# A state-space mixer with routed experts on one core: the direct term, the first tiles' state products and the closing rows are placed elsewhere

## The edit

The direct term becomes a function `own_tokens(t)`, called behind `sources(t)`, so in the `mid` of the tile before; the last tile's stands inside `sources`, behind the first slot's product. `Y` has three buffers instead of two. A batch row's first tile (0 and 8) has no product with the state, no scaling and adding of it and no zeroed S1; S is copied from its bank. Of the closing rows, `fin` 0 stands ahead of the last tile's `mid`, `fin` 2 is done by GpSimd behind that `mid`, and `fin` 1 stays on VectorE. An expert unit that holds only a `fy` goes ahead of `mid`.

```diff
+Y_RING = 3
-              ("sum", LAST + 3): [*(("fin", g, 0) for g in range(FIN)), *(("last", LAST + c, 0) for c in range(FIN))],
+              ("norm", LAST + 2): [("fin", 0, 0)],
+              ("mid", LAST + 3): [("fin", FIN - 1, 0)],
+              ("sum", LAST + 3): [*(("fin", g, 0) for g in range(1, FIN - 1)), *(("last", LAST + c, 0) for c in range(FIN))],
...
-    for unit in units[:1]:
+    early_units = [unit for n, unit in enumerate(units) if n == 0 or unit[0][0] == "fy" and len(unit) == 1]
+    for unit in early_units:
         steps += unit
...
                     scaled(j)
+                    if j == 0 and t == TILES - 1:
+                        own_tokens(t)
...
+            def own_tokens(t):
+                par, q = t % 2, t // GT
+                pool.wait_ge(a_moved, a_of("turn", t))
+                if t >= Y_RING:
+                    pool.wait_ge(a_moved, a_of("tail", t - Y_RING))
+                x = XBC[q % 2][:, 0:HB, cols_of(t)]
+                # the four operations of the direct term, as before
...
-                if kind == "head" and t == 0:
+                if kind == "turn" and t == 0:
                     sources(0)
+                    own_tokens(0)
...
+                if kind == "fin" and t == FIN - 1:
+                    # waits as on VectorE
+                    nc.gpsimd.tensor_tensor(out=ZG[t], in0=ZO[t], in1=ZG[t], op=ALU.mult).then_inc(fin_chain[t], 1)
+                    pool.wait_ge(fin_chain[t], 1)
+                    nc.gpsimd.tensor_tensor(out=ZX[t], in0=ZX[t], in1=ZG[t], op=ALU.add).then_inc(fin_made[t], 1)
...
                 if kind == "mid":
-                    # direct term of t; zero S1 where u == 0
+                    if u > 0:
+                        # S1 from S, as before
                     if t + 1 < TILES:
                         sources(t + 1)
+                        if t + 1 < TILES - 1:
+                            own_tokens(t + 1)
...
# VectorE, mid
-                    scale(OFF)
+                    if t % TB:
+                        scale(OFF)
...
+                    if t % TB:
+                        tt(y_of(t), y_of(t), z, ALU.add).then_inc(d_moved, 1)
...
+                        tt(S, bank_of_d(new)[:, :], S1, ALU.add).then_inc(d_moved, 1)
+                    else:
+                        nc.vector.tensor_copy(S, bank_of_d(new)[:, :]).then_inc(d_moved, 1)
...
-                if kind == "fin":
+                if kind == "fin" and t < FIN - 1:
```

More of the change, by code:

```diff
@@ L191, in tile_steps @@
     steps += conv * (not early)
-    for unit in units[1:]:
-        steps += unit
+    for unit in units:
+        steps += unit * (unit not in early_units)
     steps += [("tail", t - 1, 0)] * (u > 0)
@@ L211, in schedule @@
         out.append((kind, t, i, a, d))
-        a, d = a + CHUNKS[kind][0], d + CHUNKS[kind][1]
+        a, d = a + CHUNKS[kind][0], d + CHUNKS[kind][1] - (kind == "mid" and t % TB == 0)
     return out, place, a, d
@@ L311, in mixer_moe_kernel @@
         DAR = [part(2 * HEADS) for _ in range(2)]
-        Y = [part(DIN).rearrange("p (b t) -> p b t", b=HB) for _ in range(2)]
+        Y = [part(DIN).rearrange("p (b t) -> p b t", b=HB) for _ in range(Y_RING)]
         SQ = part(DIN).rearrange("p (b t) -> p b t", b=HB)
@@ L391, in mixer_moe_kernel @@
         o_scaled = sem("o_scaled")
-        fin_chain, fin_made, last_chain, last_made = sems("fin_chain fin_made last_chain last_made")
+        last_chain, last_made = sems("last_chain last_made")
+        fin_chain, fin_made = ([sem(f"fin_{n}{g}") for g in range(FIN)] for n in ("chain", "made"))
         block = ctx.enter_context(nc.Block())
@@ L404, in bit @@
             return ap.rearrange("p b (q o m) -> p b q o m", o=2, m=m)[:, :, :, value, :]
-        OFF, NEW = PAIRS, PAIRS + 1
+        OFF = PAIRS
         def bank_of_a(n):
@@ L420, in d_of, with y_of, scaled_of, news @@
             return AT[kind, t, 0][1] + j + 1
+        def y_of(t):
+            return Y[t % Y_RING]
+        def scaled_of(t, c):
+            return t * (PAIRS + 1) - (t + TB - 1) // TB + c + 1
+        def news(t):
+            return OFF + (t % TB > 0)
         def conv_of(q, i):
@@ L503, in store_fin @@
             def store_fin(g):
-                sp.wait_ge(fin_made, g + 1)
+                sp.wait_ge(fin_made[g], 1)
                 sp.dma_start(out_dram[:, g * GT:(g + 1) * GT, :], ZX[g]).then_inc(z_stored, 16)
@@ L630, in sources @@
                     scaled(j)
+                    if j == 0 and t == TILES - 1:
+                        own_tokens(t)
                 pool.wait_ge(e2_ready, 4 * t + 1)
                 scaled(SUF)
+            def own_tokens(t):
[4 more added lines that the diff above has]
+                x = XBC[q % 2][:, 0:HB, cols_of(t)]
+                nc.gpsimd.tensor_tensor(out=W1[par], in0=W1[par], in1=ET[t % 4][:, 0:HALF],
+                                        op=ALU.mult).then_inc(w1_ready, 1)
+                nc.gpsimd.tensor_tensor(
+                    out=y_of(t), in0=x, in1=ETS[par].unsqueeze(1).to_broadcast([P, HB, P]),
+                    op=ALU.mult).then_inc(yd_made, 1)
+                pool.wait_ge(w1_ready, t + 1)
+                if t > 0:
+                    pool.wait_ge(y0_ready, t)
+                nc.gpsimd.tensor_tensor(
+                    out=YN, in0=bit(x, 0, 0)[:, :, :, 0], in1=W1[par].unsqueeze(1).to_broadcast([P, HB, HALF]),
+                    op=ALU.mult).then_inc(yn_made, 1)
+                pool.wait_ge(yd_made, t + 1)
+                pool.wait_ge(yn_made, t + 1)
+                y = bit(y_of(t), 0, 1)[:, :, :, 0]
+                nc.gpsimd.tensor_tensor(out=y, in0=y, in1=YN, op=ALU.add).then_inc(y0_ready, 1)
             def carry(q):
@@ L664, in pool_step @@
                         in_=FY[par], in_offset=None).then_inc(g_scattered[par], 16)
+                if kind == "fin" and t == FIN - 1:
+                    pool.wait_ge(o_scaled, t + 1)
+                    pool.wait_ge(g_back[t], 16)
+                    pool.wait_ge(x_back[t], 16)
+                    nc.gpsimd.tensor_tensor(out=ZG[t], in0=ZO[t], in1=ZG[t], op=ALU.mult).then_inc(fin_chain[t], 1)
+                    pool.wait_ge(fin_chain[t], 1)
+                    nc.gpsimd.tensor_tensor(out=ZX[t], in0=ZX[t], in1=ZG[t], op=ALU.add).then_inc(fin_made[t], 1)
                 if kind == "rn":
@@ L670, in pool_step @@
                 if kind == "mid":
[L671 to L699, removed]
+                    u = t % TB
+                    if u > 0:
+                        pool.wait_ge(d_moved, d_of("mid", t - 1, news(t - 1)))
                         nc.gpsimd.tensor_tensor(
@@ L793, in act_step @@
                     if t > 3:
-                        act.wait_ge(s1_ready, t - 2)
+                        act.wait_ge(d_moved, d_of("mid", t - 3, news(t - 3)))
                         act.wait_ge(hg_ready, t - 2)
@@ L828, in act_step @@
                     if t > 1:
-                        act.wait_ge(d_moved, d_of("mid", t - 2, NEW))
+                        act.wait_ge(d_moved, d_of("mid", t - 2, news(t - 2)))
                     nc.scalar.activation(DT2[par].rearrange("p (r h) -> p r h", r=2),
@@ L851, in act_step @@
                         act.wait_ge(a_moved, a_of("tail", t - 1))
-                    nc.scalar.activation(SQ, Y[par], ACT.Square).then_inc(sq_made, 1)
+                    nc.scalar.activation(SQ, y_of(t), ACT.Square).then_inc(sq_made, 1)
                 if kind == "tail":
@@ L993, in pe_step @@
                         ins.then_inc(d_written, 1)
[L995 to L1007, removed]
+                    if u > 0:
+                        bank = bank_d(d + OFF)
+                        pe.wait_ge(d_moved, d_of("mid", t - 1, news(t - 1)))
+                        for blk in range(HB):
+                            ins = nc.tensor.matmul(bank[:, blk * P:(blk + 1) * P], lhsT=S[:, blk * P:(blk + 1) * P],
+                                                   rhs=XBC[q % 2][:, HB + 1, cols_of(t)], start=True, stop=True)
+                        ins.then_inc(d_written, 1)
+                    bank = bank_d(d + news(t))
                     pe.wait_ge(x_scaled, (t + 1) * XSLOTS)
@@ L1018, in pe_step @@
                     for blk in range(HB):
-                        nc.tensor.matmul(bank[:, 0:DM], lhsT=Y[par][:, blk, :], rhs=W_OUT[:, blk, :],
+                        nc.tensor.matmul(bank[:, 0:DM], lhsT=y_of(t)[:, blk, :], rhs=W_OUT[:, blk, :],
                                          start=(blk == 0), stop=(blk == HB - 1))
@@ L1226, in add @@
                         c, second = (lev - 1) // 2, lev % 2 == 0
-                        dve.wait_ge(p_chain, t * P_TILE + c + 1)
+                        dve.wait_ge(p_chain, scaled_of(t, c))
                         if second:
@@ L1235, in add @@
                         z = bank_of_d(d + c)[:, :].rearrange("p (b n) -> p b n", b=HB)[:, :, at:at + HALF]
-                        y = bit(Y[par], lev, 1)
```

(26 more changed lines are left out.)

## What the kernel has to compute

```python
# x: (2, 1024, 256); xn = layernorm(x)
proj = xn @ in_proj_w.T                  # gate (512), xBC (512 + 128 + 128), dt (64 heads)
xBC  = silu(causal_conv4(xBC) + conv_b)  # x, B, C
dt   = softplus(dt + dt_bias);  A = -exp(A_log)
# state-space scan: state h = exp(dt*A) h + dt * B x^T ;  y = C h + D * x
hg   = y * silu(gate)
s    = (hg * rsqrt(mean(hg*hg) + eps) * norm_w) @ out_proj_w.T
# top-1 of 8 experts
p, e = max(sigmoid(xn @ router_w))
g    = silu(p * ((silu(xn @ gate_w[e]) * (xn @ up_w[e])) @ down_w[e]))
out  = x + s * g
```

## Baseline

| what | before |
|---|---|
| median of 3 runs | 465.73 us (464.01 to 471.29) |
| the profiled execution's own time | 467.3 us |
| its span in the trace | 465.5 us |
| PE busy | 387.1 us (83%) |
| DVE busy | 309.5 us (66%) |
| POOL busy | 220.6 us (47%) |
| ACT busy | 191.8 us (41%) |
| granted PE clock, mean | 0.932 of full |
| HBM traffic | 174 GB/s over the span |

### One profiled run, no edit

The page is one execution under the profiler, slowest core; times in us unless marked ns, Lnnn a source line. Parts: engine busy times, 40 slices in busy tenths (PEclk is TensorE's granted clock), DMA queues, the critical chain, the costliest instruction groups (busy, mean ns, idle before and its releaser), DMA issues. The chain is left out here.

```text
span 465.5 us, 7191 instructions
## 1 busy us (share of the span) xinstructions
PE 387.1 (83%) x2312; PEld 318.1 (68%) x2312; DVE 309.5 (66%) x622; ACT 191.8 (41%) x474; POOL 220.6 (47%) x284
## 2 busy tenths in 40 slices
PE   0886876657999999797999996997999999998831
PEld 0664454527688888577789775876788899997620
DVE  5746937765765668788564858677556476585667
ACT  1236853161364444461455441451273532533510
POOL 3200378944450543709184706408264457748730
PEclk9998988786999999898999999997999999999965
DMA  8950035860456656343675726453574566967455
GB/s 277 300 137 0 35 128 170 252 208 17 156 193 186 196 213 201 109 105 125 214 216 208 224 87 197 126 177 116 196 231 161 163 222 185 327 192 253 133 182 180
DMA packets 56470, 81.41 MB, mean 175 GB/s; under 512 B 5136, under 2 KB 34832, under 8 KB 56304
## 3 DMA queue, kind: packets, MB, share of 16 engines
q1 hardware_dynamic: 54560, 75.82, 51.4%
q0 software_dynamic: 1872, 5.13, 2.9%
HBM read 64.37 MB, written 16.56 MB: 174 GB/s over the span
## 5 line engine op out<-in xcount | busy, mean ns | idle before, releaser
L1040 PEld LDWEIGHTS BANK<-ARENA 128*128 128x128 f32 x736 | 92.2, 205 | 23.8 <-issue 10.8
L1040 PE MATMUL BANK<-ARENA 128*128 128x128 f32 x736 | 93.3, 288 | 16.9 <-DVE ARENA L1095 8.9
L662 POOL DMA_INDIRECT gate_rows<-ARENA x23 | 22.8, 992 | 137.3 <-DVE ARENA L1284 84.2
L616 POOL TENSOR_TENSOR ARENA<-ARENA 128x512 f32<-128x512 f32 x64 | 84.4, 1329 | 3.8
L1173 DVE SCALAR_TENSOR_TENSOR ARENA<-BANK,CONVC,ARENA 128x511 f32<-128x511 f32 (+2 forms) x72 | 53.7, 748 | 41.4 <-ACT ARENA L721 22.0
L938 PE MATMUL BANK<-ARENA,W_MAIN 128*128 128x512 f32 x160 | 74.5, 612 | 0.0
L1095 DVE TENSOR_TENSOR ARENA<-ARENA,BANK 128x256 f32<-128x256 f32 (+1 forms) x112 | 50.7, 453 | 16.7 <-POOL ARENA L691 13.0
L938 PEld LDWEIGHTS BANK<-ARENA,W_MAIN 128*128 128x128 f32 x160 | 30.8, 199 | 34.9 <-issue 33.9
L990 PE MATMUL BANK<-ARENA 128*128 128x128 f32 x384 | 47.9, 281 | 6.8 <-POOL ARENA L616 6.1
L990 PEld LDWEIGHTS BANK<-ARENA 128*128 128x128 f32 x384 | 46.7, 196 | 9.0 <-issue 6.9
L1095 DVE TENSOR_TENSOR BANK<-BANK,ARENA 128x512 f32<-128x512 f32 x64 | 44.3, 692 | 6.2 <-ACT ARENA L885 6.2
(11 more groups left out here) (124 smaller groups left out, 625.2 us busy)
## 6 DMA issues: line engine op xcount, KB each, us to landing
ARENA<-source_rows SPq DMA_DIRECT2D x96, 144.0 KB, 3.2
ARENA<-in_w_gate SPq DMA_DIRECT2D x23, 512.0 KB, 4.1
ARENA<-in_w_up SPq DMA_DIRECT2D x23, 512.0 KB, 5.0
ARENA<-in_w_down SPq DMA_DIRECT2D x23, 512.0 KB, 6.2
source_rows<-ARENA SPq DMA_DIRECT2D x16, 288.0 KB, 4.0
ARENA<-in_x SPq DMA_DIRECT2D x8, 512.0 KB, 6.1
ARENA<-x_by_expert SPq DMA_DIRECT2D x23, 129.0 KB, 5.5
ARENA<-gate_rows SPq DMA_DIRECT2D x4, 512.0 KB, 5.6
```

Of the source, the lines that this page charges most:

```text
L616: nc.gpsimd.tensor_tensor(out=rows, in0=E2[par][:, slot, :].unsqueeze(1).to_broadcast([P, HD, HEADS]), in1=rows, op=ALU.mult).then_inc(x_s ...
L662: pool.indirect_dma_start(out=g_dram, out_offset=bass.IndirectOffsetOnAxis(ap=TOKENS[:, t:t + 1], axis=0), in_=FY[par], in_offset=None).th ...
L1040: ins = nc.tensor.matmul(bank[:, f * P:(f + 1) * P], lhsT=WEXP[:, slot, at:at + P], rhs=FXT[par][:, j, :], start=(j == 0), stop=(j == DK - 1))
```

## A guess before measuring

TensorE was taken to set the pace over most of the run, but to stand still where a tile's VectorE chain starts late; 5 + 4.5 + 1.5 + 6 = 17 us, 465.7 - 17 = 449 us, range 443 to 456 us.

## On the chip

The edit saved 3.9% of the run time.

The changed kernel took 448.07 us (median of 4 runs, 446.80 to 450.19) beside 466.30 us for the kernel before: a ratio of 0.9609 with a 95% interval of 0.9564 to 0.9654, so 18.2 us or 3.9% less.

The account below looks back on a forecast made before the run.

Parts of the forecast that it names:

- A tile's VectorE chain starts late behind the direct term, and TensorE stands behind it: GpSimd computes the direct term only after an expert's scatter; VectorE waits 13.0 us for GpSimd, TensorE 8.9 us for VectorE.
- Of TensorE's 8.9 us of waits behind VectorE most goes, taken as 5 us: Direct term a tile earlier removes most of these waits; counted as 5 us because VectorE's other work remains.
- The zeroed state and its product go, 4.5 us in tile 8 and 1.5 us in tile 0: Tile 8: TensorE's 3.71 us wait and 1.13 us multiplying, taken as 4.5 us; tile 0: about 1.5 us of VectorE work.
- The close gives about 6 us: Closing rows: 4.8 us leave VectorE's path at the end, and the last tile's chain starts only about 1.2 us earlier.
- The way to no gain: VectorE stalls at the moved closing pair until gate rows land, waits merely change engine; near 461 us, within 2% chance 0.12.

## Looking back

### Why the prediction was right in its total, and wrong in how it was made up

The prediction said 449 us (443 to 456); the kernel took 448.07 us, 0.9609 of the time before (0.9564 to 0.9654). The main cause is that GpSimd computes a tile's direct term one tile earlier. With that part alone the kernel before took 0.9688 of its time (about 14.5 us less), and with it put back the changed kernel rose from 0.9609 to 0.9894 (13.3 us). The total held by luck in its terms: one was far too small, another far too large, and the two errors made up for each other.

- **A tile's VectorE chain starts late behind the direct term, and TensorE stands behind it: right.** VectorE's waits for that term fell from 13.0 to 2.9 us, and TensorE's longest wait for VectorE at an expert's first products from 3.4 to 1.4 us.
- **Of TensorE's 8.9 us of waits behind VectorE most goes, taken as 5 us: the direct term was mis-sized.** It is worth 13 to 15 us in all, with the last tile's 2.9 us, of which the prediction had counted about 1.2 in its closing term. It counted TensorE's idle time and then discounted it. Left out were the matmuls behind a stall: behind tile 8, 32 of them took 6.57 us at a granted clock of 0.56 before, and 3.81 us at 1.00 after, so the wait that shrank by 2.0 us was worth 4.8 us. Left out as well was that GpSimd zeroes the state behind the direct term: with that term alone moved, TensorE's wait for the zeroed state in tile 8 fell from 3.71 to 0.62 us, and the time from tile 7's sum of squares on VectorE to tile 8's from 46.07 to 41.80 us.
- **The zeroed state and its product go, 4.5 us in tile 8 and 1.5 us in tile 0: right in kind, somewhat too large.** Left out alone they gave a ratio of 0.9917 (0.9878 to 0.9957), about 3.9 us, and beside the moved direct term about the same (0.9688 to 0.9600). The step gave the whole wait in tile 8 to the zeroed state, but the two parts overlap there: the time between the two sums of squares fell by 3.5 us with this part alone, by 4.3 us with the direct term alone, and by 6.3 us with both. In tile 0 the sum of squares came 0.7 us earlier, which shows nothing, as that start differs by 2.9 us among the traces of the eight kernels.
- **The close gives about 6 us: this step failed.** The new closing rows alone gave a ratio of 0.9976 (0.9952 to 0.9999), and with the old ones put back the changed kernel took 0.9600 (0.9559 to 0.9640) against 0.9609. The 4.8 us that leave VectorE behind the last tile are really there: 7.28 us of operations became 2.48. But the last tile's chain began 2.8 us later than with the old closing rows. The prediction took about 1.8 us for this (the last tile's wait of 2.96 us for its direct term, less the 1.2 us that it kept), and the 1.2 us that it kept are a gain of the direct term and not of the close. It looked for the cost in the right place: VectorE stood 3.32 us ahead of the first closing group and then ran it for 3.41 us before it came to the last tile's chain, and 2.5 of the 2.8 us arise there. The last expert result, moved ahead of tile 14's chain, also waited 4.10 us for a scatter, but that chain began only 0.3 us later than with the old rows (1.2 us counted from tile 12's sum of squares), as VectorE had to wait 2.72 us for ScalarE there anyway. Of the 1.9 us that were left, 1.2 went behind the last operation.
- **The way to no gain: VectorE stalls at the moved closing group, and the earlier direct term only turns waits for GpSimd into waits for VectorE.** The stall came, 3.32 us of it, and with the group's own 3.41 us it put off the last tile's chain by 2.5 us. The second half did not come: with the direct term alone moved, TensorE's waits for VectorE at an expert's first products fell from 8.9 to 4.9 us and the kernel gained 3.1%.
- The third row buffer, which the prediction did not judge, is not shown to matter: with the moved term and two buffers the kernel took 0.9655 of the time before, with three 0.9688, and the intervals overlap.

### What to carry to other kernels

When every engine walks one list of steps, a term that needs no late input should be computed ahead of the step at which its engine waits, not behind it; here an engine that was busy 47% of the span held the whole chain back because its short work stood behind a wait of 17.7 us. A stall of TensorE is priced by its idle time and by the slower matmuls that follow it, read from the rows of both traces. Work that is moved off an engine's end gains little if it lands on that engine's path elsewhere: here 4.8 us left the end, and the group that was moved forward began 3.3 us after VectorE was free for it and put off the last tile's chain by 2.5 us. And a wait in one engine's order costs only what it adds to the wait that stands there already: 4.10 us at one step put off the next chain by 0.3 to 1.2 us.

### What the runs showed of the hardware that was not expected

A wait of TensorE of 3.40 us was followed by 32 matmuls at a granted clock of 0.56, one of 1.38 us by the same matmuls at 1.00: the step from the one to the other gained 2.0 us of wait and 2.8 us of matmul time. Other waits of TensorE ahead of 32 such matmuls lie between: behind 2.05 us, in the changed kernel with the direct term put back, they took 3.81 us at 1.00; behind 2.52 us, in tile 4 of the kernel before, 5.23 us at 0.72; behind 3.05 us, in the kernel before with only the state products left out, 5.26 us at 0.71.

Two 1024-column operations on GpSimd (2.35 and 2.00 us) ran beside VectorE's chain of the last tile, and that chain was no longer for it: from its first scaling to its last product 6.97 us with them (428.23 to 435.20) and 6.97 without (425.39 to 432.36). Ahead of it, two such operations on VectorE took 3.41 us while GpSimd worked, against 2.48 us where it stood idle; there both engines had all their operands in SBUF, while most of the chain's operations read or write a PSUM bank. Whether that difference is the cause was not tried.
